# Sixteen-head attentions: query and output projection trade places in a batch, maxima first in VectorE's order, router scores and values inside the batches

### What is the reference?

```python
q, k, v = proj(query, Wq, SQ), proj(key, Wk, SKV), proj(value, Wv, SKV)   # heads of 16
scores = einsum('bhqd,bhkd->bhqk', q, k) / sqrt(16)  (+ attention_bias in layer 1)
probs = softmax(scores, axis=-1)
out = einsum('bhqk,bhkd->bhqd', probs, v) -> (B, SQ, 256)
x = x + tanh(g_xattn[n]) * (out @ Wo.T)              # layer 3 has biases bq, bkv, bp
# the experts behind it route by
aff = layernorm(x) @ centroids.T        # layer 1
gate = softmax(layernorm(x) @ Wg + bg)  # layer 3
```

### What does the change do?

TensorE: `project_q(b+2)` moves from the end of a batch to behind `find(b+1, 0)`, and `project_out(b-1)` takes its place behind `turn_max(b+1)`, with a wait for the copy of the queries of b+2. The router scores of 12 tiles are computed in the last two batches and behind them, in bank 7 instead of bank 0. Layer 1's values are computed among the first scores and in batch 0. VectorE: `update_batch` and `statistics` act on b-2 instead of b-1, the maxima come first, `normalise` in the last batch stands ahead of the norm, constants are split. GpSimd: keys are spread first, the norm's powers come a batch later. ScalarE's order in a batch is unchanged.

```diff
             def project_q(b):
-                wait(pe, norm.x_updated, TPB * (b - 2))
+                wait(pe, norm.x_updated, TPB * (b - 3))
                 wait(pe, q_ready, b - 1)
...
             def project_out(b):
                 pe.wait_ge(mixed_ready, KD * b + KD)
-                wait(pe, q_ready, min(b + 2, BATCH - 1))
+                wait(pe, q_ready, min(b + 3, BATCH - 1))
+                wait(pe, norm.x_updated, TPB * b)
...
+            if key_bias:
+                pe.wait_ge(consts_ready, 1)
+            find(0, 0)
+            values(0)
+            find(0, 1)
+            project_q(1)
+            values(1)
             pe.wait_ge(consts_ready, consts)
-            find(0, 0)
-            project_q(1)
-            find(0, 1)
-            if not given.values_ahead:
-                given.tensor_values(pe, range(2))
             turn_max(0)
-            if not given.values_ahead:
-                given.tensor_values(pe, range(2, 4))
-                pe.wait_ge(given.v_ready, BATCH // 2)
-            pe.wait_ge(max_ready, TPB)
 
             for b in range(BATCH):
                 ahead = BATCH - 1 - b
                 shift(b, 0)
-                if b >= 1:
+                if b == 0:
+                    values(2)
+                else:
                     attend(b - 1, 1)
+                if ahead >= 1:
+                    find(b + 1, 0)
+                if ahead >= 2:
+                    project_q(b + 2)
                 if b >= 2:
                     norm.tensor(pe, TPB * (b - 2), 0)
                 if ahead >= 1:
-                    find(b + 1, 0)
-                if b >= 1:
-                    project_out(b - 1)
+                    find(b + 1, 1)
+                attend(b, 0)
                 if b >= 2:
                     norm.tensor(pe, TPB * (b - 2) + 1, 1)
-                if ahead >= 1:
-                    find(b + 1, 1)
-                attend(b, 0)
                 shift(b, 1)
                 if ahead >= 1:
                     turn_max(b + 1)
-                if ahead >= 2:
-                    project_q(b + 2)
+                if b == 0:
+                    pe.wait_ge(q_ready, 2)
+                    values(3)
+                else:
+                    project_out(b - 1)
+                if ahead == 1:
+                    pe.wait_ge(partsT_ready, BATCH)
+                    logits(3, TILES - 3 * TPB)
+            logits(4, TILES - 2 * TPB)
             attend(BATCH - 1, 1)
-            pe.wait_ge(probs_ready, KD * BATCH)
-            norm.tensor(pe, TILES - 2 * TPB, 0)
-            chip.logits.some(pe, 2, norm)
+            logits(3, TILES - 2 * TPB)
             project_out(BATCH - 1)
-            norm.tensor(pe, TILES - 2 * TPB + 1, 1)
-            chip.logits.some(pe, TILES - TPB - 2, norm)
+            for u in range(TPB):
+                norm.tensor(pe, TILES - 2 * TPB + u, u)
+            logits(2, TILES - TPB)
             for u in range(TPB):
                 norm.tensor(pe, TILES - TPB + u, u)
...
         @block.vector
...
             for b in range(BATCH):
+                if b == 0:
+                    values(2)
+                elif b == 1:
+                    values(3)
+                else:
+                    update_batch(b - 2)
+                    statistics(b - 2)
+                if b + 1 < BATCH:
+                    maximum(b + 1, 0)
                 if b >= 2:
-                    apply(b - 2)
+                    apply(b - 2, 0)
+                if b + 1 < BATCH:
+                    maximum(b + 1, 1)
+                if b >= 2:
+                    apply(b - 2, 1)
                 if b >= 1:
                     normalise(b - 1, 1)
                 if b + 1 < BATCH:
+                    copy_max(b + 1)
+                if b >= 2:
                     for u in range(TPB):
-                        maximum(b + 1, u)
-                if b >= 1:
-                    update_batch(b - 1)
+                        again(b - 2, u)
                 normalise(b, 0)
-                if b + 1 < BATCH:
-                    copy_max(b + 1)
-                if b >= 1:
-                    statistics(b - 1)
-            apply(BATCH - 2)
-            normalise(BATCH - 1, 1)
-            update_batch(BATCH - 1)
-            statistics(BATCH - 1)
-            apply(BATCH - 1)
+                if b >= 2:
+                    share(b - 2)
+            last = BATCH - 1
+            update_batch(last - 1)
+            statistics(last - 1)
+            normalise(last, 1)
+            for u in range(TPB):
+                apply(last - 1, u)
+                again(last - 1, u)
+            share(last - 1)
+            update_batch(last)
+            statistics(last)
...
         @block.gpsimd
...
             for b in range(BATCH):
+                if b + 2 < BATCH:
+                    spread_keys(b + 2)
...
+                if b >= 2:
+                    powers(b - 2)
                 feed.low(pool, b, 0)
                 if b + 1 < BATCH:
                     split_max(b + 1)
-                if b + 2 < BATCH:
-                    spread_keys(b + 2)
                 feed.low(pool, b, 1)
-                if b >= 1:
-                    for u in range(TPB):
-                        norm.gpsimd(pool, TPB * (b - 1) + u, u)
```

More of the change, by code:

```diff
@@ L126, in __init__, with place @@
         self.weights = chip.sb("gate_weights", [P, KD, EXPERTS], F32)
-        self.out = chip.bank[:, 0, 0:TILES * EXPERTS]
+        self.place(0, 0)
+    def place(self, n, at):
+        self.out = self.chip.bank[:, n, at:at + TILES * EXPERTS]
     def tile(self, pe):
@@ L280, in vector_apply_again, with vector_share @@
             self.twice.apply(dve, t, u, nth(self.chip.x, t), nth(self.keep_again, t))
+    def vector_share(self, dve, t, u):
         if self.share is not None:
@@ L366, in __init__ @@
         self.chip, self.at, self.copies = chip, 0, []
+        self.logits_at = 0, 0
         self.loaded = chip.nc.alloc_semaphore(name=f"{name}_loaded")
@@ L409, in start @@
         self.chip.finished.append(self.loaded)
+        self.chip.logits.place(*self.logits_at)
         return len(self.copies)
@@ L760, in __init__ @@
         self.layer, self.key_bias = layer, layer == 1
+        self.logits_at = 7, SEQ
         self.values_ahead = layer == 3
@@ L778, in __init__ @@
         self.ring = [chip.bank[:, n, :] for n in ((2, 3) if self.key_bias else (4, 5))]
-        self.v_bank = [chip.bank[0:KEYS, n, :] for n in (4, 5)]
+        self.v_bank = [chip.bank[0:KEYS, n, :] for n in ((4, 5, 4, 5) if self.values_ahead else (4, 5, 4, 6))]
         self.sems = []
@@ L868, in tensor_values @@
                 pe.wait_ge(self.kT_ready, 2 * KD)
-            wait(pe, self.v_ready, n - 1)
+            if self.values_ahead:
+                wait(pe, self.v_ready, n - 1)
+            elif n == 2:
+                pe.wait_ge(self.v_ready, 1)
             for b in (2 * n, 2 * n + 1):
                 for k in range(KD):
-                    last = pe.matmul(self.v_bank[n % 2][:, b % 2 * DIM:(b % 2 + 1) * DIM],
+                    last = pe.matmul(self.v_bank[n][:, b % 2 * DIM:(b % 2 + 1) * DIM],
                                      self.chip.ctxT[:, k, b * KEYS:(b + 1) * KEYS],
@@ L882, in vector_values @@
                 out = self.v_pairs[:, n * HEADS:(n + 1) * HEADS, r, r * HEAD:(r + 1) * HEAD]
-                rows = self.v_bank[n % 2].rearrange("p (g r d) -> p g r d", r=2, d=HEAD)[:, :, r, :]
+                rows = self.v_bank[n].rearrange("p (g r d) -> p g r d", r=2, d=HEAD)[:, :, r, :]
                 if self.key_bias:
@@ L944, in multi_head_attention @@
         quarters = [slice(QUARTER * j, QUARTER * (j + 1)) for j in range(QUARTERS)]
-        consts = 4
+        consts = 5 + key_bias
         block = ctx.enter_context(nc.Block())
@@ L959, in project_q @@
             def project_q(b):
-                wait(pe, norm.x_updated, TPB * (b - 2))
+                wait(pe, norm.x_updated, TPB * (b - 3))
                 wait(pe, q_ready, b - 1)
+                if not given.values_ahead and b == 3:
+                    pe.wait_ge(given.v_ready, 4)
                 for m in range(KD):
@@ L995, in shift @@
                 if c == 0:
+                    if b == 0:
+                        pe.wait_ge(consts_ready, consts)
                     pe.wait_ge(partsT_ready, b + 1)
@@ L1014, in attend @@
                 wait(pe, mixed_ready, KD * (b - 1) + c + 1)
+                if not given.values_ahead:
+                    pe.wait_ge(given.v_ready, 4 if b > 3 else 3 - c)
                 for r in range(2):
@@ L1032, in project_out, with values, logits @@
                 last.then_inc(out_ready, 1)
-            pe.wait_ge(consts_ready, consts)
-            find(0, 0)
-            project_q(1)
-            find(0, 1)
-            if not given.values_ahead:
-                given.tensor_values(pe, range(2))
+            def values(n):
+                if not given.values_ahead:
+                    given.tensor_values(pe, [n])
```

(102 more changed lines are left out.)

### What does the profiler show before the change?

The page is one execution under the profiler, slowest core; times in us unless marked ns, Lnnn a source line. Parts: engine busy times, 40 slices in busy tenths (PEclk is TensorE's granted clock), DMA queues, the critical chain, the costliest instruction groups (busy, mean ns, idle before and its releaser), DMA issues. The chain is left out here.

```text
span 1282.5 us, 25420 instructions
## 1 busy us (share of the span) xinstructions
PE 984.9 (77%) x8508; PEld 703.0 (55%) x8508; DVE 726.1 (57%) x1681; ACT 453.1 (35%) x1050; POOL 473.3 (37%) x691
## 2 busy tenths in 40 slices
PE   5777377996547888740899926899998869988998
PEld 3656266995334555440899912355656545656443
DVE  4575344553294576656455535546663745763876
ACT  2462122442112344324433305656652223441210
POOL 1473712775342344326011153657662222431200
PEclk9996678998677899755999966999997968996999
DMA  3463206993113111047777622000000100000000
GB/s 115 122 164 133 103 20 212 355 357 124 58 33 132 51 49 41 25 147 277 277 257 262 214 65 73 1 2 1 1 1 7 44 15 18 22 17 1 17 25 25
DMA packets 70819, 123.80 MB, mean 97 GB/s; under 512 B 15585, under 2 KB 41979, under 8 KB 70715
## 3 DMA queue, kind: packets, MB, share of 16 engines
q1 hardware_dynamic: 63131, 101.66, 23.9%
q0 software_dynamic: 7584, 20.72, 4.8%
HBM read 53.00 MB, written 24.64 MB: 61 GB/s over the span
## 5 line engine op out<-in xcount | busy, mean ns | idle before, releaser
L317 ACT ACTIVATE xnT<-bank 128x256 f32<-128x256 f32 (+1 forms) x112 | 41.7, 384 | 155.7 <-PE bank L306 155.1
L2566 PE MATMUL bank<-l0f_x_high,l_weights 128*128 128x256 bf16 x256 | 51.3, 316 | 33.0 <-issue 20.5
L3342 PE MATMUL bank<-room,xnT 128*128 128x128 bf16 x1104 | 67.1, 222 | 0.0
L3354 PE MATMUL bank<-l_weights,room 128*128 x552 | 65.0, 273 | 2.3 <-DVE room L3382 2.1
L3342 PEld LDWEIGHTS bank<-room,xnT 128*128 128x128 bf16 x1104 | 65.3, 99 | 0.3
L2975 POOL DMA_DIRECT2D l_results<-keep x23 | 12.6, 546 | 132.5 <-DVE keep L3082 132.5
L2781 PE MATMUL bank<-room,l0r_placed 128*128 128x128 bf16 x936 | 61.2, 224 | 0.0
L1862 POOL TENSOR_TENSOR l2x_probs<-l2x_probs,l2x_inverse 128x333 f32<-128x333 f32 x64 | 49.2, 791 | 25.2 <-DVE l2x_inverse L1769 25.1
L2781 PEld LDWEIGHTS bank<-room,l0r_placed 128*128 128x128 bf16 x936 | 58.1, 101 | 0.6
L3354 PEld LDWEIGHTS bank<-l_weights,room 128*128 128x128 bf16 x552 | 52.7, 98 | 9.7 <-issue 2.9
L2566 PEld LDWEIGHTS bank<-l0f_x_high,l_weights 128*128 128x128 bf16 x256 | 28.0, 111 | 48.0 <-issue 36.4
(11 more groups left out here) (467 smaller groups left out, 2774.5 us busy)
## 6 DMA issues: line engine op xcount, KB each, us to landing
xnT<-l_weights SPq DMA_DIRECT2D x23, 1024.0 KB, 5.3
l0r_placed<-l_weights SPq DMA_DIRECT2D x39, 512.0 KB, 4.7
l0w_staging<-in_L_ffn_weights SPq DMA_DIRECT2D x16, 480.0 KB, 3.8
l_weights<-in_L_ffn_weights SPq DMA_DIRECT2D x16, 384.0 KB, 3.2
room<-in_L_ffn_weights SPq DMA_DIRECT2D x12, 512.0 KB, 6.0
room<-l_rows SPq DMA_DIRECT2D x39, 128.0 KB, 4.1
l_results<-room POOLq DMA_DIRECT2D x39, 128.0 KB, 4.3
xnT<-in_L_ffn_weights SPq DMA_DIRECT2D x8, 512.0 KB, 7.7
```

The costliest lines, as they stand in the source:

```text
L317: act.activation(self.chip.xnT[:, :, span(t, P)], bank[:, 0:DIM].rearrange("p (k n) -> p k n", k=KD), ACT.Copy).then_inc(self.copied, 1)
L2566: last = pe.matmul(self.bank[:, c, branch * width:(branch + 1) * width], self.weights[w][:, at:at + P], x[:, s, k, :], start=(i == 1), sto ...
L3342: last = pe.matmul(h_bank[u][:, m * P:(m + 1) * P], placed.parts[w][:, u, at:at + P], x[:, u, k, :], start=(s == 1), stop=(s == PARTS * KD))
L3354: last = pe.matmul(bank[:, 2 + u, 0:DIM], h[:, u, c * P:(c + 1) * P], expert_part(split[:, w, :, :], e, KD * hidden_width + c * DIM, DIM), ...
```

### How long did it take before?

| | |
|---|---|
| median of 3 runs | 1285.71 us (1282.05 to 1289.37) |
| profiled execution | 1284.32 us, span 1282.5 us |
| TensorE busy | 984.9 us, 77% of the span |
| VectorE busy | 726.1 us, 57% |
| ScalarE busy | 453.1 us, 35% |
| GpSimd busy | 473.3 us, 37% |
| 428 to 528 us (layer 1, inside the batches) | TensorE busy 83.99 of 100 us, granted clock 0.90 |
| 528 to 552 us (layer 1, last batch) | TensorE busy 18.21 of 24 us, clock 0.72 |
| 1066 to 1152 us (layer 3, inside the batches) | TensorE busy 76.17 of 86 us, clock 0.96 |
| 1152 to 1176 us (layer 3, last batch) | TensorE busy 20.12 of 24 us, clock 0.71 |

### Did it help?

The kernel now needs 0.75% more time.

The changed kernel took 1296.63 us (median of 13 runs, 1292.74 to 1299.89), the kernel before 1287.32 us beside it (13 runs, 1282.05 to 1292.04): 1.0075 times as long, 95% interval 1.0056 to 1.0095. The profiled execution of the changed kernel has a span of 1293.5 us, against 1282.5 before. The page's totals are nearly the same: TensorE is busy for 992.0 us (984.9 before), VectorE for 726.8 (726.1), ScalarE for 451.3 (453.1), GpSimd for 468.0 (473.3). What changed is when.

The account below looks back on a forecast made before the run. TensorE was taken to work nearly without a break inside a batch, leaving its waits and slow clock to win. Layer 1 about 16 us less, layer 3 about 4 more: 1274 us, range 1260 to 1286.

Parts of the forecast that it names:

- the wait for the query copy: Batches 1 to 5, both layers: moved output projection waits until ScalarE, after the second chunk's exponentials, has copied the next queries.
- an estimate of 8 to 15 us, say 11: Layer 3's batches: total loss, from 1.5 us a batch and up to 1.6 us more at half clock.
- up to 1.6 us more: Layer 3's batches: extra loss per batch if the output projection falls to half clock.
- The idleness was put at 2.6 us: Batches 1 to 5 of each layer: TensorE idleness coming back, 1.96 + 0.60 us less the maxima's turn.
- 14 us in layer 1 and 8 in layer 3: Gain at the layers' ends: late projection fills idleness, router's 48 matmuls (7.14 us) leave the last path.
- 4 more, partly lost in batch 0: Layer 1's head: gain in us from half of the values leaving it.
- stay level: Layer 1's batches: trade 2.3 us of old idleness for 2.6 us of new, so no net change.
- the strongest way to the other side: Slower, about 1295 us: query-copy wait drops both layers' clock beyond the projection, layer 1 loses 3 us a batch; slower 0.13.

### Why was the prediction wrong?

The prediction was 1274 us, 12 us less than before; measured was 9 us more. It had the mechanism of the loss right, the wait for the query copy; three of its sizes were off, and one loss was missed. In the profile the misses are some 9 us at layer 1's end, 8 in layer 3's batches, 7 in a stall of layer 1 that was not foreseen and 3 at layer 3's end; the heads of the two layers gave some 7 us more than forecast.

- **Main cause of the outcome.** Output projection and next queries share a bank, so the moved projection waits until ScalarE has copied the queries, and ScalarE makes the second chunk's exponentials first. TensorE stands idle for 2.52 us in layer 3 and the projection then takes 3.52 us in place of 1.99, at a granted clock of 0.55 in place of 1.00. A batch of layer 3 went from 13.65 to 17.0 us, and its stage from 148.4 to 157.9. With a third slot for the queries, which lets the copy come before those exponentials, and nothing else changed, the kernel took 0.9752 times the time before, and a batch 13.2 us; with layer 3's attention put back to what it was, 1.0003. The Trainium skill says in "PSUM — Partial Sum Buffer", section "Engine vs sequencer instructions", that ScalarE works its queue strictly in order; the trace agrees: the copy starts at 1107.87 us, where the exponentials, 1.87 us from 1106.10 on, come to their end.

- **The step that failed first: "an estimate of 8 to 15 us, say 11" for layer 3.** Its batches took 19.2 us more: 13.3 in the four of the middle, 5.8 in batch 6, 0.2 in batch 1. The prediction counted 1.5 us a batch for the wait, five times, and granted the half clock only as a possibility of "up to 1.6 us more"; it came in all five projections (3.34 to 3.57 us), and cost 1.55 us a batch: with five useless matmuls in the wait, which keep the clock and leave the wait, a batch took 15.45 us and the kernel 0.9946 times the time before, and a batch in which the clock stayed up by itself took 15.45 us as well. So a batch of the middle lost 3.35 us, a little over the sum's upper bound of 3.1 (1.5 and 1.6). (The idleness was put at 2.6 us and measured 2.37 and 2.52; the sum's own terms, 1.96 and 0.60 us less a turn of 0.28, give 2.3.) The fifth wait, in the stretch to batch 6, was priced like the others and cost more: behind the slow projection TensorE waited 1.87 us for the norm, where no query projection stands any longer, its attention products ran at half clock (1.94 us in place of 1.07), and 19.4 us replaced 13.65. With the third slot this stretch took 13.2 us, so the loss hangs on the same wait.

- **The ends: "14 us in layer 1 and 8 in layer 3".** From batch 6's second chunk of scores (`shift`) on they gained 4.8 and 4.7 us. Of layer 1's 4.8 us 1.2 are lost again right behind the stage, where four tiles of router scores are left in place of two. Most of the router's scores did leave the last path and the projection did fill the exponentials' time, but the last projection still waits 0.9 us and takes 3.6 to 3.8 us at half clock, and in layer 1 TensorE now waits 1.9 us for the norm in the last batch, where no query projection stands ahead of it. The waits of two batches were counted as won outright.

- **Layer 1's head: "4 more, partly lost in batch 0".** It won 6.4 us, and lost 6.8 in batch 0. This loss was not seen. VectorE zeroes a strip of memory, from which 16 transfers then clear rows; the change moved that zeroing from ahead of the first maximum to behind the first copy of the maxima. The transfers stand ahead of the expert weights in SyncE's queue, and the weights started at 411.6 in place of 402.1 us; TensorE waited 6.58 us at the end of that chain. With the zeroing put back alone the kernel took 1.0008 times the time before, 0.67% less than the change as a whole, and the wait was gone; its profile shows layer 1 only 1.8 us shorter, since more projections then fell to half clock. It is the second cause of the outcome: with it and layer 3's attention both put back, the kernel took 0.9942 times the time before.

- **Right, in part by luck:** that layer 1's batches "stay level", trading one wait for another: 67.4 and 67.3 us for four. The new wait was 2.4 us, where the old ones were 2.2 to 2.6, but the half clock, which the prediction left in place behind it, came in only two of the four projections, against four of four before; with the zeroing put back it came in three, and the same four batches took 69.0 us. Layer 3's head, which the prediction left out, gained 5.1 us.

So the strongest way to the other side was named (the wait for the copy, with the clock, at about 1295 us), but as a case in which layer 1 would lose 3 us a batch too. That did not happen; layer 3 alone, with the unseen stall and the smaller gain at the ends, was enough, and that 1295 lies near the measured 1296.63 is chance.

### What carries over to other kernels?

Before work is moved into another engine's dead time, follow each of its waits to the engine that ends it and look at what that engine does first: here the dead time was the exponentials', and the buffer that the moved work needed was freed by the same ScalarE behind them. One more slot, which lets the copy go ahead, turned the same reordering from a loss into a gain (0.9752 against 1.0075). And when an instruction is moved out of a head, see which transfers wait for it and what stands behind them in the queue.

### What did the runs show of the hardware that was not expected?

Work whose result nobody reads made the kernel faster: five matmuls of 128x256 in a wait that stayed as long as it was took the kernel from 1.0075 to 0.9946 times the time before, since the projection behind it took 1.9 us and no longer 3.5. After 2.37 to 2.56 us of idleness TensorE ran the projection at half clock in seven of ten batches (all five of layer 3, two of five in layer 1, where it took 1.97 us in the others after the same idle time). After 0.22 us (third slot) and after 1.23 us inside layer 3's batches before, it never did; but in the first of layer 3's batches before it did so after 1.33 us (clock 1.00 ahead of the wait, 0.53 in the projection):

```profile
1069.49 3.68 PE L1030 MATMUL bank<-room,l3x_mixedT 128*128 128x256 f32 x8 [1.33 <-DVE l3x_mixedT L1149]
```

The Trainium skill tells of this in "TensorE: Matmul & The Clock Gate", section "HAM oscillation — how this bites in real kernels": an engine whose bursts are broken by waits can fall back to half clock in every turn of its loop. The trace agrees for layer 3, and shows for layer 1 that equal waits need not have equal clocks. Which of them fall is not chance alone: with layer 3's attention put back and layer 1 left as changed, the same two of layer 1's five were slow, the third and the fourth, each within 0.02 us of its time here; in the two kernels with the zeroing put back, only the fourth kept the full clock.
